# Small work placed anew over the cycles of a fused xLSTM and mixture-of-attention kernel, and GpSimd scaling with pointer factors

## The edit

Small work moves between cycles and engines, the PSUM banks of the router's transpose and logits are exchanged, the wait for an emptied ps_v moves behind the first transposes in cycles 0, 5 and 6, the LSTM's moments run for row b+3 (one more block of cycles is unrolled), and GpSimd scales in four pieces. The parts that follow are cut from the diff; peeled prologue and loop bounds are left out.

GpSimd:

```diff
-            def norm_affine(q):
...
+            def residual(q):
+                pool.wait_ge(s["h3_ready"], 2 * q + 2)
+                pool.tensor_tensor(seq(xs, q, 2 * D), seq(xs, q, 2 * D), h_tok[:, :], ALU.add).then_inc(s["x1_ready"], 1)
+
+            def tokens_in(q):
+                pool.tensor_copy(x_cur[:, :], x_hT[:, :]).then_inc(s["xcur_ready"], 1)
 
             def scaled(n, p, r):
                 u = 2 * (p % 2) + r
                 pool.wait_ge(s["fac_ready"], 2 * n + r + 1)
                 for h in range(2):
-                    pr = tile2(prob[u][:, h * 512:(h + 1) * 512])
-                    pool.tensor_tensor(pr, pr, bc(fac[:, u * 4 + 2 * h:u * 4 + 2 * h + 2], T),
-                                       ALU.mult).then_inc(s["scaled_ready"], 1)
+                    for j in range(2):
+                        c = 2 * h + j
+                        pr = prob[u][:, c * T:(c + 1) * T]
+                        if c == 0:
+                            ins = pool.tensor_tensor(pr, pr, fac[:, u * 4:u * 4 + 1].to_broadcast([128, T]), ALU.mult)
+                        else:
+                            ins = pool.tensor_scalar(pr, pr, fac[:, u * 4 + c:u * 4 + c + 1], None, ALU.mult)
+                    ins.then_inc(s["scaled_ready"], 1)
...
-                if q2 is not None and p == 4:
-                    norm_affine(q2)
-                if exists(n - 3) and p != 4:
+                if exists(n - 3):
                     summed(n - 3, (p - 3) % PAIRS, b if p >= 3 else b - 1)
...
-                if q1 is not None and p == 0:
-                    rsqrt(rs1, ve1, "ve1_ready", "rs1_ready", q1)
...
+                if q2 is not None and p == 6:
+
+                    pool.wait_ge(s["v_ps"], n + 2)
+                    pool.wait_ge(s["xhT_ready"], q2 + 1)
                 scaled(n, p, 0)
+                if q2 is not None and p == 6:
+                    tokens_in(q2)
+                if q2 is not None and p == 0:
+                    residual(q2)
+                if q0 is not None and p == 7:
+                    rsqrt(rs1, ve1, "ve1_ready", "rs1_ready", q0)
```

ScalarE: `e_i = exp(...)` moves from cycle 1 to cycle 2 (`input_exp`), the gate's exponential from the start of cycle 6 to the end of cycle 5, the router's relu to the start of cycle 4, and the copy to x_cur goes to GpSimd:

```diff
-                if q2 is not None and p == 6:
-                    gate_exp(q2)
+                if q2 is not None and p == 4:
+                    router_hidden_t(q2)
...
-                if q2 is not None and p == 4:
-                    router_hidden_t(q2)
+                if q1 is not None and p == 2:
+                    input_exp(q1)
                 if q2 is not None and p == 6:
-                    tokens_in(q2)
                     choices_t(q2)
...
+                if q2 is not None and p == 5:
+                    gate_exp(q2)
```

VectorE (the router's norm with gain and bias is now done here, in two fused steps):

```diff
+            def router_gain(q):
+                for j in range(2):
+                    dve.scalar_tensor_tensor(hr_g[:, j * R:(j + 1) * R], hr[:, j * R:(j + 1) * R], mv3[:, 2 * j:2 * j + 1],
+                                             lng_bc[:, :], ALU.subtract, ALU.mult).then_inc(s["hrg_ready"], 1)
...
-                if q1 is not None and p == 1:
-                    normed_in(q1)
                 maxes(n, p, 0)
                 if exists(n - 1):
                     factors(n - 1, (p - 1) % PAIRS, 1, b if p >= 1 else b - 1)
+                if q2 is not None and p == 3:
+                    router_hidden(q2)
...
                 maxes(n, p, 1)
-                if q2 is not None and p == 3:
-                    router_hidden(q2)
-                if q2 is not None and p == 5:
-                    logits(q2)
...
                 if q1 is not None and p == 0:
-                    moments_in(q1)
+                    normed_in(q1)
...
                 if q2 is not None and p == 3:
                     router_moments(q2)
+                    router_gain(q2)
...
                 if q2 is not None and p == 5:
-                    choose(0, q2)
+                    choose(1, q2)
...
                 factors(n, p, 0, b)
                 if q2 is not None and p == 0:
-                    residual(q2)
+                    hidden_scaled(q2)
...
-                if q1 is not None and p == 4:
+                if q2 is not None and p == 4:
+                    logits(q2)
+                    choose(0, q2)
+                if q1 is not None and p == 5:
                     denominator_chunk(q1, 1)
                     denominator_chunk(q1, 2)
-                if q2 is not None and p == 5:
-                    choose(1, q2)
...
+                if q0 is not None and p == 7:
+                    moments_in(q0)
```

TensorE:

```diff
                 scores(n, p)
 
-                if exists(n - 3):
-                    pe.wait_ge(s["om_ready"], n - 2)
-                else:
-                    pe.wait_ge(s["v_ready"], n + 1)
+                if p in (1, 2, 3, 4, 7):
+                    ps_v_emptied(n)
...
-                if q2 is not None and p == 5:
-                    logits(q2)
+                if q2 is not None and p == 4:
+                    router_hidden_t(q2)
...
                     to_keys(n - 1, (p - 1) % PAIRS, 0)
+                if p not in (1, 2, 3, 4, 7):
+                    ps_v_emptied(n)
...
                 if q2 is not None and p == 4:
-                    router_hidden_t(q2)
+                    logits(q2)
```

More of the change, by code:

```diff
@@ L107, in xlstm_moe_attention @@
         rs3 = sb("rs3", [128, 2])
-        hr_n = sb("hr_n", [128, 2 * R])
         hr_g = sb("hr_g", [128, 2 * R])
@@ L147, in xlstm_moe_attention @@
         h_ps ssq_ready htok_ready ms_ready rms_ready h3_ready x1_ready stats2 mv2_ready ve2_ready rs2_ready xn2_ready
-        xn2_ps xhT_ready hr_ps hr_ready stats3 mv3_ready ve3_ready rs3_ready hrn_ready hrg_ready hrb_ready
+        xn2_ps xhT_ready hr_ps hr_ready stats3 mv3_ready ve3_ready rs3_ready hrg_ready hrb_ready
         hrT_ps hrT_ready lg_ps lg_ready top diff_ready ediff_ready goh_ready goh_ps gT_ready mask_ps mask_ready
@@ L245, in summed, with cycle @@
                     pool.tensor_copy(g_cur[:, :], g_T[:, :]).then_inc(s["gcur_ready"], 1)
-            def cycle(b, p, q2, q1):
+            def cycle(b, p, q2, q1, q0):
                 n = PAIRS * b + p
@@ L256, in cycle @@
                     scaled(n - 1, (p - 1) % PAIRS, 1)
-                if exists(n - 3) and p == 4:
-                    summed(n - 3, (p - 3) % PAIRS, b)
-                if q1 is not None and p == 0:
-                    rsqrt(rs1, ve1, "ve1_ready", "rs1_ready", q1)
                 if q2 is not None and p == 1:
@@ L272, in _ @@
             rsqrt(rms, ms, "ms_ready", "rms_ready", 0)
+            residual(0)
             rsqrt(rs2, ve2, "ve2_ready", "rs2_ready", 0)
@@ L275, in _ @@
             pool.wait_ge(s["w_small"], 16 * NSMALL)
-            norm_affine(0)
+            pool.wait_ge(s["xhT_ready"], 1)
+            tokens_in(0)
             input_times_z(1)
+            rsqrt(rs1, ve1, "ve1_ready", "rs1_ready", 2)
             for p in range(PAIRS):
-                cycle(0, p, 1, 2)
-            with pool.Fori(1, B - 2) as b:
+                cycle(0, p, 1, 2, 3)
+            with pool.Fori(1, B - 3) as b:
                 for p in range(PAIRS):
-                    cycle(b, p, b + 1, b + 2)
+                    cycle(b, p, b + 1, b + 2, b + 3)
             for p in range(PAIRS):
-                cycle(B - 2, p, B - 1, None)
+                cycle(B - 3, p, B - 2, B - 1, None)
             for p in range(PAIRS):
-                cycle(B - 1, p, None, None)
+                cycle(B - 2, p, B - 1, None, None)
+            for p in range(PAIRS):
+                cycle(B - 1, p, None, None, None)
             summed(LAST - 2, PAIRS - 3, B - 1)
@@ L312, in forget_input, with input_exp @@
                                scale=1.0 / CAP).then_inc(s["th_ready"], 1)
+            def input_exp(q):
                 act.wait_ge(s["th_ready"], q + 1)
@@ L333, in router_hidden_t @@
                 act.wait_ge(s["hrT_ps"], q + 1)
-                act.activation(hr_T[:, :], ps_m[:, 0:128], ACT.Relu).then_inc(s["hrT_ready"], 1)
+                act.activation(hr_T[:, :], ps_v[:, 0:128], ACT.Relu).then_inc(s["hrT_ready"], 1)
             def gate_exp(q):
@@ L345, in choices_t @@
                 act.activation(g_T[:, :], ps_m[:, 0:T], ACT.Copy).then_inc(s["gT_ready"], 1)
[L347 to L350, removed]
             def k_evac(n, p):
@@ L405, in _ @@
             forget_input(0)
+            input_exp(0)
             output_z(0)
@@ L409, in _ @@
             forget_input(1)
+            input_exp(1)
             routed_t(0)
@@ L415, in _ @@
             gate_exp(0)
-            tokens_in(0)
             choices_t(0)
@@ L421, in _ @@
             for p in range(PAIRS):
-                cycle(0, p, 1, 2)
-            with act.Fori(1, B - 2) as b:
+                cycle(0, p, 1, 2, 3)
+            with act.Fori(1, B - 3) as b:
                 for p in range(PAIRS):
-                    cycle(b, p, b + 1, b + 2)
+                    cycle(b, p, b + 1, b + 2, b + 3)
             for p in range(PAIRS):
-                cycle(B - 2, p, B - 1, None)
```

(82 more changed lines are left out.)

## The program it belongs to

```python
def lstm(x):                                   # x: (16, 256, 128), normed
    i, f, o, z = split(x @ W + b)
    i = 10 * tanh((i + input_bias) / 10); f = -softplus(f)
    # scan over tokens: m = max(f + m, i); c, n decayed by exp(f + m_old - m)
    # h = sigmoid(o) * c / (n + 1e-6), with c += exp(i - m) * tanh(z), n += exp(i - m)
    return h / sqrt(mean(h ** 2) + 1e-8) * scale

def ffn(x):                                    # normed again; tokens in groups of 256
    hr = relu(layernorm(x @ rW1.T + rb1) * ln_g + ln_b)
    gates = top2_softmax(hr @ rW2.T + rb2)      # 8 experts, two per token
    for e in range(8):                          # 16 heads of 8 features
        q, k, v = (x @ w[e].T + bias[e] for w in (qW, kW, vW))
        p = softmax(q @ k.T / sqrt(8))
        acc += gates[e] * (p @ v @ oW[e].T + ob[e])
    return acc

x = x + lstm(layernorm(x))
x = x + ffn(layernorm(x))
```

## Where the time went without the edit

| what | before |
|---|---|
| time, median of three | 1191.81 us |
| profiled execution, its time | 1192.14 us |
| its span | 1190.0 us |
| PE busy | 1084.0 us (91%) |
| DVE busy | 968.6 us (81%) |
| ACT busy | 873.6 us (73%) |
| POOL busy | 703.6 us (59%) |
| chain that ended last | PE 54%, DVE 21%, issue 11%, ACT 9%, POOL 4% |

### One profiled run, no edit

One profiled execution on the slowest core, in us unless ns is written; L12 is line 12 of the kernel. 1 busy time (PEld: TensorE's weight loads), 2 busy tenths in 40 slices (PEclk: granted clock), 3 DMA queues, 4 the chain that ended last, 5 costly groups with the idle time before them and its releaser, 6 DMA issues.

```text
span 1190.0 us, 26451 instructions
## 1 busy us (share of the span) xinstructions
PE 1084.0 (91%) x8144; PEld 815.5 (69%) x8144; DVE 968.6 (81%) x2212; ACT 873.6 (73%) x2965; POOL 703.6 (59%) x784
## 2 busy tenths in 40 slices
PE   3589999989999899999989999899999989999997
PEld 2366766767677676766767677676766767676775
DVE  5788888888888888888888888888888888868653
ACT  2288687777786777687777877777687777877874
POOL 1266566665666656566565666656566565666654
PEclk9999999999999999999999999999999999999999
DMA  4000000000000000000000000000000000000000
GB/s 175 0 2 1 6 1 0 4 0 4 0 0 4 0 4 0 4 0 0 4 0 4 0 0 4 0 4 0 4 0 0 4 0 4 0 6 1 2 6 5
DMA packets 9470, 7.68 MB, mean 6 GB/s; under 512 B 1880, under 2 KB 8160, under 8 KB 9440
## 3 DMA queue, kind: packets, MB, share of 16 engines
q1 hardware_dynamic: 9008, 7.04, 1.8%
q10 hardware_dynamic: 432, 0.26, 0.1%
HBM read 5.20 MB, written 2.10 MB: 6 GB/s over the span
## 4 chain that ended last, share of the span: by engine, by line
PE 54%; DVE 21%; issue 11%; ACT 9%; POOL 4%; DVEq 1%; DMA 0%; ACTq 0%; POOLq 0%
PE ps_s L825 13%; PE ps_v L849 11%; PE ps_t L837 10%; ACT prob L362 6%; PE ps_m L864 5%; DVE negmax L610 4%; PE ps_m L808 4%; POOL prob L232 3%; PE ps_m L809 3%; PE ps_v L814 3%; DVE h_tok L514 2%; DVE eq L565 2%; DVE eq L566 1%; DVE q_m L599 1%; DVE o_m L627 1%
## 5 line engine op out<-in xcount | busy, mean ns | idle before, releaser
L232 POOL TENSOR_TENSOR prob<-prob,fac 128x512 f32<-128x512 f32 x512 | 533.1, 1062 | 267.5 <-DVE fac L621 265.6
L362 ACT ACTIVATE prob<-ps_s,negmax 128x256 f32<-128x256 f32 x1024 | 473.3, 486 | 156.4 <-DVE negmax L610 156.4
L610 DVE TENSOR_REDUCE negmax<-ps_s 128x4 f32<-128x1024 f32 x256 | 312.6, 1221 | 21.6 <-PE ps_s L825 21.2
L368 ACT ACTIVATE probT<-ps_t 128x512 f32<-128x512 f32 x512 | 282.8, 619 | 23.7 <-PE ps_t L837 21.3
L837 PE MATMUL ps_t<-ident,prob 128*128 128x128 f32 x2048 | 281.9, 276 | 16.3 <-ACT probT L368 6.7
L825 PE MATMUL ps_s<-k_m,q_m 64*128 64x256 f32 x2048 | 266.5, 395 | 10.0 <-ACT prob L362 8.0
L837 PEld LDWEIGHTS ps_t<-ident,prob 128*128 128x128 f32 x2048 | 228.2, 141 | 54.9 <-POOL prob L232 31.7
L849 PE MATMUL ps_v<-probT,v_m 128*64 128x256 f32 x2048 | 250.9, 387 | 0.9 <-DVE o_m L627 0.8
L825 PEld LDWEIGHTS ps_s<-k_m,q_m 64*128 64x128 f32 x2048 | 184.6, 187 | 89.1 <-ACT prob L362 57.6
L362 ACT ACTIVATION_READ_ACCUMULATOR prob<-ps_s,negmax 128x1 f32 x1024 | 224.2, 219 | 0.0
L849 PEld LDWEIGHTS ps_v<-probT,v_m 128*64 128x64 f32 x2048 | 136.2, 137 | 83.0 <-issue 24.0
(11 more groups left out here) (103 smaller groups left out, 979.1 us busy)
## 6 DMA issues: line engine op xcount, KB each, us to landing
out<-xs SPq DMA_DIRECT2D x16, 128.0 KB, 1.8
xs<-in_x SPq DMA_DIRECT2D x1, 768.0 KB, 10.8
q_w<-in_qW SPq DMA_DIRECT2D x1, 512.0 KB, 5.8
k_w<-in_kW SPq DMA_DIRECT2D x1, 512.0 KB, 6.7
v_w<-in_vW SPq DMA_DIRECT2D x1, 512.0 KB, 7.5
v_b<-in_vb SPq DMA_DIRECT2D x1, 512.0 KB, 8.3
o_w<-in_oW SPq DMA_DIRECT2D x1, 512.0 KB, 9.4
w_gates<-in_W ACTq DMA_DIRECT2D x1, 256.0 KB, 3.3
```

The costliest lines, as they stand in the source:

```text
L232: pool.tensor_tensor(pr, pr, bc(fac[:, u * 4 + 2 * h:u * 4 + 2 * h + 2], T), ALU.mult).then_inc(s["scaled_ready"], 1)
L362: act.activation(prob[u][:, c * T:(c + 1) * T], ps_s[r][:, c * T:(c + 1) * T], ACT.Exp, bias=negmax[:, u * 4 + c:u * 4 + c + 1], accum_out ...
L368: act.activation(probT[2 * (p % 2) + r][:, h * 512:(h + 1) * 512], ps_t[h][:, :], ACT.Copy).then_inc(s["pT_ready"], 1)
L610: dve.tensor_reduce(negmax[:, u * 4:u * 4 + 4], ps_s[r][:, :].rearrange("p (c k) -> p c k", c=4), AX.X, ALU.max, negate=True).then_inc(s[" ...
```

## Timing with the edit

Slower: a run takes 8.1% more time than it did.

The changed kernel takes 1286.63 us (median of four runs, 1286.05 to 1291.07) against 1191.62 us for the kernel before on the same chip: a ratio of 1.081, 95% interval 1.078 to 1.083. It is slower by 95 us. The profiled execution has a span of 1284.2 us.

A forecast was written before the change was run, and what follows sets the result against it. TensorE, busy for 91% of the span, was taken to bound the steady part. Three waits made 42.5 us, three quarters kept as gain, 32 us, with no loss from GpSimd's scaling: 1160 us, range 1138 to 1189 us.

The forecast's parts named there:

- the pointer form costs about what a copy of the same size does: GpSimd's scaling: 0.40 us for each of three pieces, as a copy of 256; a unit 1.9 us instead of 2.1 us.
- The strongest way to slower: GpSimd's scaling: pointer pieces cost an addition, 2.9 us a unit, 0.8 us more; about 1220 us; slower by over 0.2%: 0.10.
- the share: A quarter to a third of 205 us added on GpSimd (256 units, 0.8 us each) reaches TensorE.
- the placement would return about 32 us: TensorE's waits for VectorE, once a batch: three quarters of 42.5 us come back, 32 us.
- the three waits that were counted: TensorE's waits: transpose for x_n 17.6 us, q and k projections for o_m 12.4 us, transpose of goh 12.5 us.
- The loss in cycle 5 that the prediction foresaw: Choice's first half beside cycle 4's scaling: small operations 1.03 us instead of some 0.17 us; o_m of cycle 5 late.

## Looking back

### Why the prediction was wrong

The forecast was 1160 us and faster; measured were 1286.63 us. The main cause of the measured outcome is the length of GpSimd's scaling with a per-partition scalar, 936 ns for a piece of 256 elements: with the two broadcast multiplications of 512 elements put back and all else of the change kept, the kernel takes 1169.88 us, so that this scaling costs 116.7 us in the changed kernel. In the kernel before, with nothing else changed, it costs 79.3 us (1270.08 against 1190.79 us).

- That the pointer form costs about what a copy of the same size does was the step that failed. The prediction put 0.40 us for a piece, from the copy's 396 ns, and 1.9 us for a unit of four pieces. Measured were 936 ns, and 3 x 936 + 632 = 3440 ns for a unit, against 2 x 1062 = 2124 ns before. There was no row of this operation on GpSimd in the trace before; the copy was the cheapest relative in sight, and the price was taken from it.
- The strongest way to slower was named rightly, a pointer form that is dear on GpSimd, but it was bounded too low: 0.73 us a piece, from the addition, and 1220 us in the end. It said that a quarter to a third of the added GpSimd time reaches TensorE; the scaling added 869.0 - 533.0 = 336 us, and 116.7 us, 35%, came through. That the share was met is in part luck, for it is not constant. Four broadcast pieces of 256 instead of two of 512 added 79 us to GpSimd and 6 us to the time; a constant multiplied in three of the pieces added another 187 us and 66 us; the pointer in place of the constant added the last 69 us and 44.5 us.
- Why only a part comes through is seen in a cycle. The scaling of the second unit starts 2.8 us after the scores, and TensorE wants its result some 2 us later. With 2.04 us of scaling the transposes run on without a gap; with 3.34 us TensorE stands still for 1.12 us, and the cycle takes 8.75 us instead of 7.48 us. GpSimd is busy for only 80% of the span and yet sets the pace in most cycles, because the scaling lies in a ring: maxima, exponentials, factors, scaling, transposes, values, the next cycle. In cycle 0 it works back to back until the second unit is scaled, and there its own list sets the pace.
- The slack in that ring is next to nothing. In the last batch, which has no small work beside it, a cycle takes 7.32 us with two broadcast pieces of 512, and 8.60 us with the pointer pieces: 1.28 us more, which is what one unit's scaling grew by (1.30 us), while the two units of a cycle put twice that on GpSimd. Four broadcast pieces of 256 lengthen a unit from 2.04 to 2.33 us and this cycle from 7.32 to 7.61 us. In cycles with small work less comes through, since other waits already held TensorE there.
- That the placement would return about 32 us was right in kind and too large: with the old scaling it gives 20.9 us. An ordinary batch is 2.07 us shorter (69.24 instead of 71.31 us), but in the profiled execution seven of 13 batches lose 1.6 us of that again, since TensorE's granted clock falls to 0.50 for the values of cycle 5; the prediction had no term for this. Of the three waits that were counted, x_n fell by 17.8 us to its first instance, and o_m left the list; goh, for which 12.5 us were counted, stayed at 16.6 us where it had been 17.3 us. The loss in cycle 5 that the prediction foresaw is there, 9.18 us instead of 7.55 us, since two small operations of the choice run beside the scaling and take 0.83 and 0.96 us; cycle 6 gives back as much, 8.56 us instead of 10.08 us.
- With the slow scaling the placement gains nothing: the pointer scaling alone, in the kernel before, takes 1270.08 us, the full change 1286.63 us. Once TensorE waits for GpSimd in nearly every cycle, the waits that the placement takes away no longer set the end. That it comes out 16.5 us slower is more than this. In the traces some 10 us are six batches in which TensorE's granted clock falls to 0.50, and some 7 us a longer cycle 0 (9.36 instead of 8.73 us), in which the placement puts an operation of 0.72 us on GpSimd ahead of the scaling. This is read from two traces and was not tried by a run; why the clock falls in some batches and not in others stays open.

### What to carry to other kernels

An operation that has no row in the trace is not to be priced by its cheapest relative: give it a range up to the dearest one, or measure it alone. Share of busy time doesn't tell what more work on an engine costs; follow one cycle from what releases the engine to who waits for it, and only what exceeds the slack there reaches the end, then in every cycle. When a change mixes a new instruction form with a new placement, time the two apart: here one part was worth 20.9 us and was buried under the other. And before a difference of 1% is explained, compare the two kernels batch by batch with the granted clock beside it: a few stretches at the lower clock can make or hide it.

### What the runs showed of the hardware

On GpSimd a multiplication of 128 x 256 float32 values by one scalar for each partition takes 936 ns, by a constant 853 ns; the multiplication by the same factor broadcast as a second tensor takes 629 to 632 ns, and a copy 391 to 397 ns. The operation with fewer tensor inputs is the slower one. The Trainium skill, in the GPSIMD Engine Reference, section 4.1 Engine selection, calls one-input operations of GpSimd roughly line-rate, and two-input ones about twice as slow as on VectorE; the copy and the multiplication by a scalar both have one tensor input and differ here by more than a factor of two, so the rule does not hold for the scalar form.

VectorE's small operations beside the scaling became shorter when the scaling came in shorter pieces. The group that norms the tokens for the router, in the kernel with the placement alone (pieces of 512) and in the one with four broadcast pieces of 256:

```profile
L535 DVE TENSOR_SCALAR x_n<-xs,mv,rs 128x128 f32 (+1 forms) x32 | 31.4, 1020 | 4.4 <-POOL rs L213 4.4
```

```profile
L537 DVE TENSOR_SCALAR x_n<-xs,mv,rs 128x128 f32 (+1 forms) x32 | 18.6, 620 | 4.3 <-POOL rs L213 4.3
```

It takes 1020 ns beside pieces of 1062 ns and 620 ns beside pieces of 629 ns. So such a VectorE instruction takes about as long as the GpSimd multiplication of two tensors that it runs beside. The Trainium skill's page SBUF — State Buffer, under "Who interferes with whom", says that the two engines share a pair of ports which one holds for a whole instruction while the other blocks; these numbers agree with it. The form with a scalar holds VectorE up much less. In the changed kernel a small operation of the choice takes 0.17 us in the middle of three pointer pieces of 0.91 us each, and the one after it 0.20 us (0.38 us in the other half of that choice), where they took 0.83 and 0.96 us beside broadcast pieces of 1.02 us:

```profile
632.08 2.72 POOL L237 TENSOR_SCALAR prob<-prob,fac 128x256 f32<-128x256 f32 x3
633.67 0.17 DVE L585 TENSOR_TENSOR eq<-lg,best 128x16 f32<-128x16 f32 x1
```

Shorter broadcast pieces relieve VectorE, 954.5 to 927.1 us busy, but the kernel is not faster for it: a unit's scaling is 0.29 us longer, and an ordinary batch takes 70.36 instead of 69.24 us.

TensorE's granted clock falls to 0.50 (1.2 instead of 2.4 GHz) for short stretches in the kernels with the new placement and two broadcast pieces or three pointer pieces, seven and six times in the 13 batches, each time after TensorE stood still for 1.58 us or 1.17 us. Sixteen matmuls, wholly or in part in such a stretch, then take 3.2 to 3.6 us instead of 1.95 us. The same standing still, in the same cycle of the other batches, is not followed by it.
